# Reordering the start, the Gelus of two groups, the begin of the convolution and the fifth split in a four-stage kernel

### What does this kernel compute?

```python
# block 0: conditioning (weights chosen per sample), then a linear layer with a routed low-rank part
h   = gelu(einsum('bct,bch->bht', x * cmask, W_sess[session]) + b_sess[session])
c   = (einsum('bht,hs->bst', h, W2) + b2) * tmask
w   = onehot(top_k(c @ W_router.T, 2)) * softmax          # per token, 2 of 8 experts
x   = x + c @ W_base.T + b_base + 2 * einsum('ter,te,eor->to', c @ A, w, B)
# block 1: a long convolution per channel (512 lags, kernel from 64 poles), then heads of a permuted MLP
y   = (causal_conv(x * mask, kernel(log_dt, C, log_A_real, A_imag)) + x * mask * D) * mask
out = x + unpermute(einsum('bhm,hmd->bhd', gelu(einsum('bhd,hdm->bhm', permute(y), up)), down))
```

### What was edited?

Four places are reordered.

1. Start. The 0/1 matrix is built with three small VectorE operations in a row in place of four, and one wait at their end. TensorE does `session_products(0)`, the bias products, `first(0)`, then `session_products(1)`; the four idle products ahead of `first(0)` are gone, and the idle products at the very start are 12 and not 10. VectorE does the second `picked_weights` after two of the four step masks; `weights(4)` and `weights(5)` come after the low half of the low-rank matrix, and `kernel_phases` after the conditioning's fourth low half.
2. In the first two groups, ScalarE does the next pair's four Gelus ahead of the group's last `result_hi`.
3. For the first four channels, the convolution's products that don't need the last quarter of the steps (3 of 4 blocks, high half of the input) are done ahead of the wait for that quarter; the rest follows, with the block of lag zero in two matmuls.
4. VectorE does `heads_split(4)` ahead of the last `conv_out`; the PSUM buffers of the units from the fifth on are turned by one so that the fifth's do not lie on the convolution's, and the wait for the last `conv_out` goes to the sixth unit.

```diff
@@ -67,8 +67,9 @@
     NQ = 4
     UNITS = NQ * HQ
     EARLY = 22
+    AHEAD = 4
     NM = NG // 2
-    WARM = 18
+    WARM = 20
     KLEN = T + P
     NI, NJ = 16, 32
     NL = NJ + 2 * NI
@@ -91,7 +92,7 @@
         p_int = sb("p_int", [P, 1], I32)
         chan_int = sb("chan_int", [P, 1], I32)
         quad_int = sb("quad_int", [P, 1], I32)
-        quad_of_p = sb("quad_of_p", [P, 1])
+        quad_of_p = sb("quad_of_p", [P, 2])
         chan_of_p = sb("chan_of_p", [P, 1])
         p_col = sb("p_col", [P, 1])
         step_of = sb("step_of", [P, KC])
@@ -107,6 +108,7 @@
         w_tab = sb("w_tab", [P, 2, HID])
         same_chan = sb("same_chan", [P, C])
         hot = sb("hot", [P, 2 * NA, 2, BPG])
+        alive = sb("alive", [P, 2 * NA, BPG])
         sid_e = sb("sid_e", [NS, B], I32)
         onehot_e = sb("onehot_e", [NS, 2, B // 2])
         bs_sb = sb("bs_sb", [NS, HID])
@@ -239,7 +241,7 @@
         ps_y = bank[0:2]
         def ps_u(v):
 
-            return duo[1 + v % 2] if v < 2 * HQ else duo[(v - 2 * HQ) % 3]
+            return duo[1 + v % 2] if v < 2 * HQ else duo[(v - 2 * HQ + 1) % 3]
 
         ps_o = bank[6:8]
 
@@ -668,10 +670,10 @@
                     result_hi(g, i)
                 for j in range(2):
                     cond_hi(2 * (m + 1) + j)
-                result_hi(g, KC - 1)
                 if g < NT - 2:
                     for r in range(4):
                         gelu(m + 2, r)
+                result_hi(g, KC - 1)
             spread(NT - 1)
             turned_hi(NT - 1)
             for i in range(KC):
@@ -706,22 +708,24 @@
             link(V.tensor_scalar(chan_int[:, :], p_int[:, :], C - 1, None, ALU.bitwise_and))
             link(V.tensor_copy(chan_of_p[:, :], chan_int[:, :]))
             link(V.tensor_scalar(quad_int[:, :], p_int[:, :], 5, None, ALU.logical_shift_right))
-            link(V.tensor_copy(quad_of_p[:, :], quad_int[:, :]))
+            link(V.tensor_copy(quad_of_p[:, 0:1], quad_int[:, :]))
+            link(V.tensor_scalar(quad_of_p[:, 1:2], quad_of_p[:, 0:1], float(BPG), None, ALU.add))
             dve.wait_ge(s_z0, 1)
             link(V.tensor_scalar(same_chan[:, :], t_row[:, 0:C], chan_of_p[:, 0:1], None, ALU.is_equal))
             dve.wait_ge(s_all, 16)
+            link(V.tensor_scalar(alive[:, :, :], sc_all[:, :, NG:NG + 2 * NA].rearrange("p r n -> p n r"), chan_of_p[:, 0:1], None,
+                                 ALU.is_gt))
             for k in range(2):
-                link(V.tensor_scalar(hot[:, :, k, :], sc_all[:, :, 0:2 * NA].rearrange("p r n -> p n r"), float(-BPG * k),
-                                     quad_of_p[:, 0:1], ALU.add, ALU.is_equal))
-                link(V.scalar_tensor_tensor(hot[:, :, k, :], sc_all[:, :, NG:NG + 2 * NA].rearrange("p r n -> p n r"), chan_of_p[:, 0:1],
-                                            hot[:, :, k, :], ALU.is_gt, ALU.mult))
+                ins = V.scalar_tensor_tensor(hot[:, :, k, :], sc_all[:, :, 0:2 * NA].rearrange("p r n -> p n r"), quad_of_p[:, k:k + 1],
+                                             alive[:, :, :], ALU.is_equal, ALU.mult)
+            link(ins)
             for i in range(NA):
                 V.tensor_tensor(pick[:, 2 * i:2 * i + 2].rearrange("p n k (r c) -> p (n k r) c", c=C),
                                 hot[:, 2 * i:2 * i + 2].rearrange("p n k r -> p (n k r)").unsqueeze(2).broadcast_to([P, 4 * BPG, C]),
                                 same_chan[:, :].unsqueeze(1).broadcast_to([P, 4 * BPG, C]), ALU.mult).then_inc(s_pick, 1)
             dve.wait_ge(s_idx, 16)
             V.tensor_scalar(row_w[:, :], sc_w[:, 0:NG], float(C), chan_of_p[:, 0:1], ALU.mult, ALU.add).then_inc(s_row, 1)
-            link(V.tensor_scalar(quad_hot[:, :], quad_iota[:, :], quad_of_p[:, 0:1], None, ALU.is_equal))
+            V.tensor_scalar(quad_hot[:, :], quad_iota[:, :], quad_of_p[:, 0:1], None, ALU.is_equal)
             V.tensor_scalar(cmask[:, :], sc_w[:, NG:2 * NG], chan_of_p[:, 0:1], None, ALU.is_gt).then_inc(s_cm, 1)
 
             dve.wait_ge(s_bs, 32)
@@ -737,7 +741,6 @@
             picked_weights(0)
             dve.wait_ge(s_bm, 1)
             V.tensor_copy(bias_h[:, :], bank[4][:, 0:B // 2]).then_inc(s_bh, 1)
-            picked_weights(1)
 
             def exp_small(dst_p, dst_scale, z, tmp_k, tmp_r):
 
@@ -945,17 +948,19 @@
             link(V.tensor_tensor(seq_part[:, :, :], seq_sb[:, :].rearrange("p (n b) -> p n b", b=BPG),
                                  quad_hot[:, :].unsqueeze(1).broadcast_to([P, NG, BPG]), ALU.mult))
             link(V.tensor_reduce(seq_col[:, :], seq_part[:, :, :], AX_X, ALU.add))
-            for n in range(4):
+            for n in range(2):
+                steps_mask(n)
+            picked_weights(1)
+            for n in range(2, 4):
                 steps_mask(n)
             kernel_rates()
-            for n in range(4, 6):
-                weights(n)
-            kernel_phases()
             dve.wait_ge(s_b2, 16)
             cond_masked(0)
             cond_masked(1)
             dve.wait_ge(s_wh, 1)
             V.tensor_tensor(ar_lo[:, :, :], ar_t, ar_hi[:, :, :], ALU.subtract).then_inc(s_wl, 1)
+            for n in range(4, 6):
+                weights(n)
             cond_lo(0)
             cond_lo(1)
             cond_masked(2)
@@ -964,6 +969,7 @@
             V.tensor_tensor(wb_lo[:, :, :], wb_t, wb_hi[:, :, :], ALU.subtract).then_inc(s_wbl, 1)
             cond_lo(2)
             cond_lo(3)
+            kernel_phases()
             for n in range(6, 8):
                 weights(n)
             for n in range(4, 8):
@@ -1075,9 +1081,12 @@
                 conv_out(EARLY // 2 - 1 + n)
                 if n >= 2:
                     heads_out(n - 2)
-            for n in range(EARLY // 2 + HQ - 1, C // 2):
+            for n in range(EARLY // 2 + HQ - 1, C // 2 - 1):
                 conv_out(n)
-            for m in range(HQ, UNITS):
+            heads_split(HQ)
+            conv_out(C // 2 - 1)
+            heads_out(HQ - 2)
+            for m in range(HQ + 1, UNITS):
                 heads_split(m)
                 heads_out(m - 2)
             heads_out(UNITS - 2)
@@ -1227,14 +1236,12 @@
                 last.then_inc(s_pw, 1)
 
             session_products(0)
-            session_products(1)
             pe.wait_ge(s_ohe, 1)
             for j in range(2):
                 last = mm(bank[4][HID * j:HID * (j + 1), 0:B // 2], bs_sb[:, :], onehot_e[:, j, :], start=True, stop=True)
             last.then_inc(s_bm, 1)
-            for n in range(4):
-                mm(bank[n % 4][:, :], warm[:, 0:P], warm[:, :], start=True, stop=True)
             first(0)
+            session_products(1)
             first(1)
             second(0)
             pe.wait_ge(s_idn, 2)
@@ -1290,15 +1297,41 @@
             linear_base(NT - 1, 3, range(KC))
             linear_lora(NT - 1, 3)
 
+            def conv_acc(h):
+                return ps_y[(h // 2) % 2][:, KC * B * (h % 2):KC * B * (h % 2 + 1)]
+
+            def conv_ahead(h):
+
+                pe.wait_ge(s_tp[h // 4], 64)
+                for part in range(2):
+                    for d in range(1, KC):
+                        block_d = slice(P * (KC - 1 - d), P * (KC - d))
+                        mm(conv_acc(h)[:, B * d:KC * B], toep(h, part)[:, block_d], u_hi[:, 0:KC - d, h, :],
+                           start=(h % 2 == 0 and d == 1 and part == 0), stop=False, skip_group_check=True)
+
+            def conv_rest(h):
+
+                for part in range(2):
+                    block_0 = slice(P * (KC - 1), P * KC)
+                    mm(conv_acc(h)[:, 0:B], toep(h, part)[:, block_0], u_hi[:, 0:1, h, :],
+                       start=False, stop=False, skip_group_check=True)
+                    mm(conv_acc(h)[:, B:KC * B], toep(h, part)[:, block_0], u_hi[:, 1:KC, h, :],
+                       start=False, stop=False, skip_group_check=True)
+                if h == 0:
+                    pe.wait_ge(s_ul, NT * KC)
+                for d in range(KC):
+                    block_d = slice(P * (KC - 1 - d), P * (KC - d))
+                    last = mm(conv_acc(h)[:, B * d:KC * B], toep(h, 0)[:, block_d], u_lo[:, 0:KC - d, h, :],
+                              start=False, stop=(d == KC - 1), skip_group_check=True)
+                last.then_inc(s_cd, 1)
+
             def conv(h):
 
                 pe.wait_ge(s_tp[h // 4], 64)
-                if h % 2 == 0 and h >= 4:
+                if h % 2 == 0:
                     pe.wait_ge(s_yf, h // 2 - 1)
-                acc = ps_y[(h // 2) % 2][:, KC * B * (h % 2):KC * B * (h % 2 + 1)]
+                acc = conv_acc(h)
                 for part, v in ((0, u_hi), (1, u_hi), (0, u_lo)):
-                    if h == 0 and v is u_lo:
-                        pe.wait_ge(s_ul, NT * KC)
                     for d in range(KC):
                         block_d = slice(P * (KC - 1 - d), P * (KC - d))
```

(16 more changed lines are left out.)

### Where does the old version spend its time?

The page is one execution under the profiler, slowest core; times in us unless marked ns, Lnnn a source line. Parts: engine busy times, 40 slices in busy tenths (PEclk is TensorE's granted clock), DMA queues, the critical chain, the costliest instruction groups (busy, mean ns, idle before and its releaser), DMA issues.

```text
span 192.9 us, 4185 instructions
## 1 busy us (share of the span) xinstructions
PE 166.3 (86%) x1654; PEld 87.8 (45%) x1654; DVE 131.3 (68%) x340; ACT 81.2 (42%) x118; POOL 68.3 (35%) x92
## 2 busy tenths in 40 slices
PE   7893979779999999799999999799989969999720
PEld 2630263423664436444537554699956441221100
DVE  4678878965998879999556624544475458888610
ACT  0309794173452344520382113200046509999900
POOL 3377600283420025300024206000777772474330
PEclk9999699999999999999999999999999999999995
DMA  3999996000035300353159999996799999279370
GB/s 105 260 333 332 369 369 121 3 0 2 0 123 183 140 0 0 117 179 146 12 145 325 348 349 349 361 377 233 245 297 340 406 412 384 70 226 371 147 280 20
DMA packets 32179, 40.90 MB, mean 212 GB/s; under 512 B 6592, under 2 KB 24160, under 8 KB 32160
## 3 DMA queue, kind: packets, MB, share of 16 engines
q1 hardware_dynamic: 27464, 27.55, 44.1%
q0 software_dynamic: 3968, 12.98, 18.3%
q10 hardware_dynamic: 728, 0.10, 0.3%
HBM read 27.96 MB, written 12.66 MB: 211 GB/s over the span
## 4 chain that ended last, share of the span: by engine, by line
PE 60%; DVE 17%; ACT 11%; issue 5%; DMA 2%; ACTq 1%; POOL 0%; DVEq 0%
PE duo L1170 17%; PE duo L1304 12%; PE duo L1325 7%; ACT hid L687 7%; PE duo L1179 4%; ACT hid L589 4%; PE duo L1123 4%; DVE tmask L802 3%; PE duo L1111 3%; PE duo L1132 2%; PE duo L1147 2%; PE duo L1336 2%; DMA sc_all<-in_sess_chan_by 2%; PE duo L1226 2%; DVE c_lo L816 2%
## 5 line engine op out<-in xcount | busy, mean ns | idle before, releaser
L687 ACT ACTIVATE hid<-duo 128x1024 f32<-128x1024 f32 x32 | 31.0, 1021 | 29.9 <-PE duo L1325 28.8
L1170 PE MATMUL duo<-c_hi,wb 128*128 128x512 f16 x128 | 41.6, 379 | 0.0
L526 POOL TENSOR_TENSOR u_lo<-u,u_hi 128x512 bf16<-128x512 f32 x15 | 17.5, 1184 | 59.3 <-ACT u_hi L615 59.3
L589 ACT ACTIVATE hid<-duo,bias_h 128x512 f32<-128x512 f32 x32 | 19.5, 692 | 14.4 <-PE duo L1111 14.4
L1170 PE MATMUL duo<-c_lo,wb 128*128 128x512 bf16 x64 | 24.3, 379 | 0.0
L1170 PEld LDWEIGHTS duo<-c_hi,wb 128*128 128x128 f16 (+1 forms) x128 | 12.5, 98 | 16.5 <-issue 3.4
L615 ACT CAST u_hi<-u 128x512 f16<-128x512 f32 x16 | 9.7, 622 | 23.2 <-DVE u L928 23.0
L928 DVE SCALAR_TENSOR_TENSOR u<-duo,bb_col,u 128x512 f32<-128x512 f32 x16 | 11.4, 746 | 9.8 <-PE duo L1179 9.7
L1336 PE MATMUL duo<-hid,down_sb 128*32 128x512 f32 x128 | 17.0, 605 | 1.0 <-ACT hid L687 1.0
L1325 PE MATMUL duo<-tmask,c_t 32*128 32x512 f16 (+1 forms) x192 | 13.3, 376 | 4.3 <-DVE tmask L1067 2.2
L480 POOL DMA_INDIRECT w_raw<-in_w_sess,row_w x12 | 11.9, 994 | 8.3 <-DVE row_w L723 4.9
(11 more groups left out here) (200 smaller groups left out, 310.3 us busy)
## 6 DMA issues: line engine op xcount, KB each, us to landing
x_sb<-in_x SPq DMA_DIRECT2D x16, 256.0 KB, 7.9
u<-in_x_steps SPq DMA_DIRECT2D x4, 1024.0 KB, 8.0
x_rows<-u SPq DMA_DIRECT2D x8, 512.0 KB, 5.2
x_sb<-k_rev SPq DMA_DIRECT2D x16, 256.0 KB, 5.7
toep<-k_rev SPq DMA_DIRECT2D x8, 256.0 KB, 5.0
y_rows<-c_hi SPq DMA_DIRECT2D x4, 512.0 KB, 7.5
toep<-in_w_base_t SPq DMA_DIRECT2D x1, 1024.0 KB, 8.1
ph<-k_rev SPq DMA_DIRECT2D x4, 256.0 KB, 6.1
```

The source lines that it names most:

```text
L526: nc.gpsimd.tensor_tensor(u_lo[:, i, :, b], u[:, g % 2, i], u_hi[:, i, :, b], ALU.subtract).then_inc(s_ul, 1)
L589: nc.scalar.activation(hid0[:, (4 * m + r) % 8, :], cond_banks(m)[r][:, :], ACT.Gelu, bias=bias_h[:, 4 * m + r:4 * m + r + 1]).then_inc(s_ ...
L687: nc.scalar.activation(hid1[:, 2 * v % 8:2 * v % 8 + 2, :], ps_u(v)[:, :, :], ACT.Gelu).then_inc(s_ug, 1)
L1170: mm(acc[:, :], w[:, k, P * i:P * (i + 1)], c[:, g % 2, k, :], start=(k == 0 and w is wb_hi and c is c0_hi), stop=False, skip_group_check= ...
```

### How fast was the old version?

| what | before |
|---|---|
| time, median of 3 runs | 194.92 us (194.3 to 195.41) |
| time of the profiled execution | 194.72 us |
| its span | 192.9 us |
| mean granted TensorE clock | 0.978 |
| TensorE busy | 166.3 us (86%) |
| VectorE busy | 131.3 us (68%) |
| ScalarE busy | 81.2 us (42%) |
| GpSimd busy | 68.3 us (35%) |
| share of the chain that ended last | PE 60%, DVE 17%, ACT 11%, issue 5% |

### Faster or slower?

The kernel now needs 1.1% less time.

The changed kernel takes 192.82 us (median of 4 runs, 191.75 to 192.88), the kernel before 194.67 us on the same chip (4 runs). The ratio is 0.9887 with a 95% interval of 0.9841 to 0.9934: faster by 1.1%, about 2.2 us (1.3 to 3.1 us; the two medians differ by 1.85 us). The two profiled executions differ by 2.0 us (span 190.9 us after, 192.9 us before).

The account below looks back on a forecast made before the run. TensorE was taken to carry most of the chain, with gaps waiting for VectorE or ScalarE at four places. Gains summed to 4.4 us, less a little for waits behind the removed ones: 190.8 us, range 189.2 to 193.2 us.

Parts of the forecast that it names:

- the start: First masked result on VectorE's list: path 1.7 us earlier, but kernel phases return ahead of the routing; net about 0.8 us.
- the moved Gelus: Second group's end: Gelus can start about 1.6 us earlier, before ScalarE's wait and copy of VectorE's last result; gain 1.5 us.
- the early convolution: TensorE's 1.5 us wait for the last copy: four channels' early products fill about 1.3 us, low half late; gain 0.8 us.
- the fifth split: TensorE's 1.9 us wait for this split goes, the sixth split follows 0.5 us too late; about 1.3 us stays.
- The strongest way to a slower time: Second picked weights late on VectorE hold masks and rates, phases add 1.1 us before routing: about 196.2 us; chance of slower 0.04.

### Why was the prediction right on the direction and twice too high in size?

I had forecast 190.8 us, 4.1 us below before; the kernel went from 194.67 to 192.82 us, by the ratio about 2.2 us. The sum was 4.4 us, less a little for waits that show up behind the removed ones: 0.8 us for the start, 1.5 us for the moved Gelus, 0.8 us for the early convolution and 1.3 us for the fifth split. One of the four terms held; the other three together gave about 0.5 us in place of 3.1 us, so the little that I took off was far too little.

**The main cause of the gain is the fifth split.** In the kernel before, VectorE did the fifth unit's split behind the last convolution's output, though the split needs nothing of it, and TensorE stood 1.9 us. Put ahead, it runs while TensorE still convolves, and the fifth rise follows without a wait. With this one move alone the kernel took 0.9923 of the time before (0.9891 to 0.9956), 1.5 us off; with all the rest and without it 0.9955 (0.9919 to 0.9990), 0.9 us. In the traces the stretch from the first to the sixth rise (a rise is the products that raise one unit of four heads) fell from 19.32 to 17.80 us, and went back to 19.26 us where the move was undone. The other five traces that have the move show 17.79 to 18.07 us, but for one with 19.33 us, in which the second unit's rows came late. The part that the move touches, from the fourth to the sixth rise, is free of that: 9.25 and 9.31 us in the two traces without the move, 7.79 to 8.07 us in all six with it, a gain of 1.2 to 1.5 us. The forecast was 1.3 us. The gain stays because ScalarE's Gelus behind the sixth rise run back to back: the rest took 32.75 us before and 32.77 us after.

**The moved Gelus gave 0.5 us, not 1.5.** The step that failed: I took the wait that the Gelus caused as the gain, and did not ask what TensorE would wait for next. Its wait there fell from 1.34 to 0.30 us, and the products behind the Gelus start 1.15 us earlier. But behind them come a few products and then transposes of a masked result, and VectorE masks only after products of the convolution's kernel and the next routing: at 83.63 us, against 83.92 us before. So the transposes end 0.61 us earlier, at 85.74 us, and 0.11 us of that the kernel had already won at its start. Of the 0.29 us on VectorE, 0.2 us is less collision with GpSimd (see the last section). The stretch that holds the Gelus, from the transposes of the first group's routed weights to the copy of the last quarter ahead of the convolution, is 79.8 us in the two traces with the old order and 79.3 us in all six with the new one, within 0.03 us each. No run moved the Gelus alone; among the six are kernels without the new start, without the early convolution and without the moved split, so none of these makes the 0.5 us.

**The early convolution gave nothing, not 0.8 us.** The step that failed: "Four channels' early products fill about 1.3 us" is right for TensorE, whose wait fell from 1.5 to 0.5 us, but I took TensorE as the path as far as the first rise. The first rise needs a split of gathered rows, and these need the first quarter stored. From 104 to 130 us the DMA engines are busy throughout (348 to 385 GB/s in the trace after, about the same before) with Toeplitz blocks, results and these rows; that this holds the store back is likely, but no run singles it out. TensorE, done earlier, stood 1.33 us ahead of the first rise where it had stood 0.28 us. With the early products taken out the kernel kept its gain (0.9876 of the time before), and the stretch from the last copy to the first rise was 19.59 us, against 19.65 us with them. Over all traces it is 19.55 to 19.59 us in the three without the early products and 18.63 to 20.38 us in the five with them, as the gathered rows land sooner or later. The times alone, with intervals of 1 us to either side, would not rule out a gain of 0.65 us.

**The start gave 0.1 us in the pair of traces, not 0.8, and nothing that the times resolve.** The forecast had the first masked result 1.7 us earlier and left 0.8 us of it after the phases (a part of the convolution's kernel) came back on VectorE ahead of the routing. Two steps failed. First, a load that had not shown up as a wait in the trace before: the step lengths land at 10.4 us, and VectorE, earlier by then, stood 2.70 us for them, so the masked result came only 1.29 us earlier. With that load and another small one issued earlier no wait was left and the masked result came at 16.02 us (16.66 to 17.74 us in four traces with the load in its old place); the ratio of 0.9812 (0.9768 to 0.9856) points the same way, but its interval overlaps with the changed kernel's. Second, the returned work was priced too low: with it VectorE needs 1.28 us more from the fourth low half to the routing, without a wait, so of the 1.39 us won by then 0.11 us is left. With the new start taken out the kernel took 0.9859 of the time before (0.9827 to 0.9892), no more than with it.

TensorE's clock hides in part what the new start could have given. TensorE, quicker through the first products, waited 3.7 us for the masked result in place of 1.7 us, and eight transposes behind it took 1.94 us in place of 1.22 us. With that wait filled by idle products they took 1.22 us again, and the path from the first masked result to the routed transposes was 23.32 us in place of 24.02 us. But this is no loss against the trace before, which had slow products there too (sixteen that take 1.09 us at full speed took 1.96 us), and one more execution with the old start waited 3.79 us and came out slow in the same way.

The strongest way to a slower time that I named, late second weights that hold masks and rates, is in the trace of the changed kernel in part: the wait of 2.6 us at the second conditioning products is one for these weights. But they came behind the masks that had waited for the step lengths, not behind TensorE.

### What carries over to other kernels?

A wait that goes away is worth no more than the distance to the next wait on the same path, so look up, for each engine that will come earlier, what it needs next and when that is there; a load that lands just in time shows no wait in the profile and becomes one when its user comes earlier. The one move that paid in full stands where the engine behind it runs without gaps to the end, as the Gelus did here behind the moved split. To tell such gains from the run-to-run spread, cut the traces at events that all kernels share: the stretch with the Gelus repeated to 0.03 us, while the stretch to the routed transposes moved by 2 us between executions of one start.

### What did the runs show of the hardware that was not expected?

**A wait that grows can cost the products behind it.** Of the traces with products at full speed ahead of the wait for the first masked result, waits of 3.25 to 3.8 us were followed by eight transposes of 1.94 us, waits of 1.7 and 2.0 us by 1.22 and 1.64 us. The windows of the changed kernel (us; busy time and count of TensorE, its weight loads, VectorE, ScalarE and GpSimd; granted clock, DMA share, GB/s) have the same thing later, behind a wait of 3.03 us at 32 to 35 us:

```profile
30.00:35.00 5.00, 2.00 (x9) 0.69 (x7) 4.52 (x17) 1.79 (x4) 0.00 (x0) 0.98 0.38 68
35.00:40.00 5.00, 4.96 (x20) 2.99 (x20) 4.62 (x18) 2.42 (x4) 2.34 (x8) 0.68 0.00 0
```

The granted clock is 0.68 from 35 to 40 us, a mean over a part at the lower level of 1.2 GHz and a part at 2.4 GHz. In the kernel before it was 1.00 there, behind a wait of 1.74 us. But it was 1.00 in the kernel without the fifth split too, behind a wait of 3.04 us, so the length of the wait alone doesn't decide it. It cost nothing at that place, because the routed weights that TensorE needed came at 41.3 us either way. The Trainium skill, page "TensorE: Matmul & The Clock Gate", part 1, says that the array's clock takes one of these two levels by how busy it has been of late; the traces agree on the two levels, and don't settle which wait of some 3 us is followed by the lower one. Executions of one and the same start differ in which of their products run slow (first conditioning transposes, products and products of the third pair: 1.94, 1.57, 1.12 us in one trace, 1.94, 1.96, 2.01 us in another), and with that in their time to the routed transposes, by 0.8 us in these two.

**VectorE stretches while GpSimd subtracts.** GpSimd's low half of the second group moved from 80.03 to 81.72 us with the Gelus. Before, the VectorE product that ran against it took 1.26 us; after, the same product took 0.42 us, and another operation, the routing's comparison, took 0.83 us in place of 0.19 us. Timelines of GpSimd and VectorE after:

```profile
81.72 1.16 POOL L528 TENSOR_TENSOR u_lo<-u,u_hi 128x512 bf16<-128x512 f32 x1 [5.90 <-ACT u_hi L617]
82.08 0.83 DVE L840 TENSOR_TENSOR rt<-lg,rs 128x32 f32<-128x32 f32 x1
```

The stretched operation ends at 82.91 us, GpSimd's at 82.88 us. The Trainium skill, page "SBUF — State Buffer", section "Who interferes with whom", says that a VectorE instruction with two inputs in SBUF contends with a GpSimd instruction that reads SBUF, and calls the hold on the ports that they share an exclusive lock; the trace agrees, as the comparison reads two buffers in SBUF and ends with GpSimd's subtraction. The stretch of 0.84 us went from a long operation to a short one, with 0.2 us less in all.
